# Two 64-row lanes in each expert block, an earlier first layer norm, and four shared steps moved ahead of the second mixture's blocks

**Profile.** How to read it: one execution, slowest core, us unless ns; L and a number is a source line. 1 busy time by engine, 2 the same in 40 slices (tenths; PEclk the granted TensorE clock), 3 DMA queues, 4 the chain that set the end, 5 groups by cost and what they waited for, 6 DMA issues and landing times.

```text
span 1365.4 us, 35668 instructions
## 1 busy us (share of the span) xinstructions
PE 1106.8 (81%) x14151; PEld 732.5 (54%) x14152; DVE 631.6 (46%) x2200; ACT 383.5 (28%) x1222; POOL 202.1 (15%) x375
## 2 busy tenths in 40 slices
PE   3878777787878777881999999999677767898898
PEld 1577777776777777630445444444233343465653
DVE  5655555555555555447122222225858865421225
ACT  2322222222222222210222222221177831133321
POOL 0000000000000000000111111114622200021222
PEclk7755555555555555565899999999889989999999
DMA  7000000000000000021544464464400040186644
GB/s 201 22 3 3 3 3 3 3 3 3 3 3 3 3 3 3 4 107 52 218 138 138 138 215 138 166 234 131 139 0 0 0 152 26 48 270 223 207 136 125
DMA packets 38810, 111.67 MB, mean 82 GB/s; under 512 B 6485, under 2 KB 6869, under 8 KB 35990
## 3 DMA queue, kind: packets, MB, share of 16 engines
q1 hardware_dynamic: 17366, 56.29, 12.3%
q0 software_dynamic: 10080, 33.04, 8.6%
q10 hardware_dynamic: 11232, 20.45, 4.0%
HBM read 82.99 MB, written 26.77 MB: 80 GB/s over the span
## 4 chain that ended last, share of the span: by engine, by line
PE 51%; DVE 21%; issue 13%; ACT 7%; DMA 4%; SPq 1%; POOL 1%; POOLq 0%; DVEq 0%; ACTq 0%
PE bank L1304 15%; PE bank L1167 9%; PE bank L1319 7%; PE bank L1188 4%; DMA work<-hid_d,tli 3%; PE bank L1238 3%; PE bank L1291 2%; PE bank L1178 2%; DVE encloc L506 2%; DVE xres L786 2%; ACT pact L1060 2%; PE bank L1144 2%; ACT prob L978 2%; ACT tg L981 2%; DVE gsum L557 1%
## 5 line engine op out<-in xcount | busy, mean ns | idle before, releaser
L1304 PE MATMUL bank<-region,work 128*128 x624 | 235.9, 522 | 4.6 <-POOLq L891 4.6
L1304 PEld LDWEIGHTS bank<-region,work 128*128 128x128 f32 x624 | 115.9, 196 | 82.5 <-issue 75.1
L1167 PE MATMUL bank<-va,th 128*16 128x2 f32 x4096 | 126.4, 167 | 20.9 <-ACT th L976 20.9
L1167 PEld LDWEIGHTS bank<-va,th 128*16 128x16 f32 x4096 | 119.3, 103 | 39.5 <-ACT th L976 37.9
L750 DVE SCALAR_TENSOR_TENSOR ga<-gth,bank 128x256 f32<-128x256 f32 (+1 forms) x78 | 28.7, 368 | 240.0 <-ACT gth L1027 240.0
L895 POOL DMA_INDIRECT work<-hid_d,tli x78 | 73.9, 948 | 417.4 <-PE bank L1291 226.1
L1144 PE MATMUL bank<-al,region 128*128 128x16 f16 x2080 | 115.8, 175 | 19.9 <-DVE al L553 19.0
L1319 PE MATMUL bank<-region,zT 128*128 x250 | 120.6, 594 | 1.2 <-DVE zT L757 1.2
L1144 PEld LDWEIGHTS bank<-al,region 128*128 128x128 f16 x2080 | 105.4, 104 | 29.1 <-DVE al L553 27.4
L1146 PE MATMUL bank<-al,region 128*128 128x16 f16 x2080 | 106.7, 174 | 0.0
L1146 PEld LDWEIGHTS bank<-al,region 128*128 128x128 f16 x2080 | 102.2, 104 | 0.0
(11 more groups left out here) (244 smaller groups left out, 1634.7 us busy)
## 6 DMA issues: line engine op xcount, KB each, us to landing
y_d<-work ACTq DMA_DIRECT2D x78, 256.0 KB, 2.1
region<-in_w SPq DMA_DIRECT2D x16, 1024.0 KB, 5.2
region<-in_w SPq DMA_DIRECT2D x32, 512.0 KB, 5.1
hid_d<-hid SPq DMA_DIRECT2D x16, 256.0 KB, 3.9
region<-in_w SPq DMA_DIRECT2D x16, 256.0 KB, 4.8
region<-in_s SPq DMA_DIRECT2D x3, 1024.0 KB, 4.8
xres<-in_x SPq DMA_DIRECT2D x8, 256.0 KB, 4.2
region<-comb_d SPq DMA_DIRECT2D x2, 1024.0 KB, 9.9
```

Of the source, the lines that this page charges most:

```text
L1167: ins = t.matmul(EB[0:B, 2 * u:2 * u + 2], th[:, u * B:(u + 1) * B], va2[:, :], start=False, stop=(u == NU - 1))
L1304: ins = t.matmul(bank[2 + b.par][x * TG:(x + 1) * TG, 0:2 * I], xgT[b.par][:, c, x * TG:(x + 1) * TG], up[:, bass.ds(at[x], 1), c, :].rear ...
```

**Timings so far.**

| what | value |
|---|---|
| time of the profiled execution | 1367.19 us |
| its span in the trace | 1365.4 us |
| PE busy | 1106.8 us (81% of the span) |
| DVE busy | 631.6 us (46%) |
| ACT busy | 383.5 us (28%) |
| chain that ended last | PE 51%, DVE 21%, issue 13%, ACT 7%, DMA 4% |
| line 1304 (up product), matmuls | 624 instructions, 235.9 us |
| line 1319 (down product), matmuls | 250 instructions, 120.6 us |
| line 895 (gather of a block's rows) | 78 issues |

**Task.**

```python
x = x + tanh(g_xattn[0]) * recurrent_attention(ctx, layernorm(x))   # 64 steps in sequence
x = x + tanh(g_ffn[0])   * mixture0(layernorm(x))                   # 16 experts, top 4, inner 256
x = x + tanh(g_xattn[1]) * attention(layernorm(x), ctx)
x = x + tanh(g_ffn[1])   * mixture1(layernorm(x))                   # 16 experts, top 2, inner 128

# both mixtures, as computed by their definition:
combine = sum over chosen experts of one_hot(expert) * normalised weight
h   = silu(x @ Wg[e].T) * (x @ Wu[e].T)
out = sum over e of combine[:, e] * (h @ Wd[e].T)  +  shared expert on every token
# the shared expert has inner size 256 in mixture0 and 512 in mixture1
```

**Change tried.** Each block of 128 rows now holds two lanes of 64 rows, and each lane has an expert of its own. An expert's last lane is padded to 64 rows, so there are at most 40 blocks in the first mixture and 24 in the second. The up and down products of a block are made as two products with 64 stationary columns each, lane 0 into partitions 0 to 63 of the bank and lane 1 into 64 to 127. Lane 0 reads the weights from their slot; the weights of lane 1 are first copied into a fixed place, the up weights by VectorE in four pieces a block, the down weights by ScalarE in one. Both mixtures have 5 weight slots; the loops over blocks are written out. Tables of the recurrence move into a shared region of SBUF to make room. In the second mixture 12 shared steps stand ahead of the blocks and 4 behind. At the front, the statistics of x and the first layer norm stand ahead of the scaling of the context table on VectorE, with the transposes and gate products on TensorE interleaved with the scale, and the loads they need are issued earlier.

```diff
-MOES = [Moe("f0", 256, 4, 1, 0, 3), Moe("f1", 128, 2, 2, 8, 4)]
+MOES = [Moe("f0", 256, 4, 1, 0, 5, 2), Moe("f1", 128, 2, 2, 12, 5, 2)]
...
-        self.NB = -(-(NTOK * top // TG + E - 1) // NS)
+        self.NS, self.TG = lanes, P // lanes
+        self.NB = -(-(NTOK * top // self.TG + E - 1) // lanes)
...
                 # VectorE, experts
+                def copy_up(n):
+                    at = v.value_load(slot[0:1, 2 * n + 1:2 * n + 2], min_val=0, max_val=mo.R)
+                    v.wait_ge(q("w_use"), n + 1)
+                    for c in range(HC):
+                        if n > 0:
+                            v.wait_ge(s["mx_up_mm"], HC * (mo.past + n - 1) + c + 1)
+                        v.tensor_copy(lane_up[m][:, c, :], wexp[m][0][:, bass.ds(at, 1), c, :].rearrange("p x n -> p (x n)")).then_inc(s["mx_up_rdy"], 1)
                 def step(b, first=False):
                     if not first:
                         outer(b.next(-1))
+                    if b.n + 1 < mo.NB:
+                        copy_up(b.n + 1)
                     inner(b)
...
                 # ScalarE, at the end of every block's step
+                def copy_down(n):
+                    at = c.value_load(slot[0:1, 2 * n + 1:2 * n + 2], min_val=0, max_val=mo.R)
+                    c.wait_ge(q("w_use"), n + 1)
+                    c.wait_ge(q("o_mm"), n + 4)
+                    c.copy(lane_down[m], wexp[m][1][:, bass.ds(at, 1), :, :].rearrange("p x c n -> p (x c) n")).then_inc(s["mx_down_rdy"], 1)
...
                 # TensorE, up product (the down product likewise)
                     for c in range(HC):
-                        for x in range(NS):
-                            ins = t.matmul(bank[2 + b.par][x * TG:(x + 1) * TG, 0:2 * I], xgT[b.par][:, c, x * TG:(x + 1) * TG],
-                                           up[:, bass.ds(at[x], 1), c, :].rearrange("p x n -> p (x n)"), start=(c == 0), stop=(c == HC - 1))
-                    ins.then_inc(q("h_mm"), 1)
+                        t.matmul(bank[2 + b.par][0:mo.TG, 0:2 * I], xgT[b.par][:, c, 0:mo.TG],
+                                 up[:, bass.ds(at, 1), c, :].rearrange("p x n -> p (x n)"), start=(c == 0), stop=(c == HC - 1))
+                        t.wait_ge(s["mx_up_rdy"], HC * (mo.past + b.n) + c + 1)
+                        t.matmul(bank[2 + b.par][mo.TG:P, 0:2 * I], xgT[b.par][:, c, mo.TG:P], lane_up[m][:, c, :],
+                                 start=(c == 0), stop=(c == HC - 1)).then_inc(s["mx_up_mm"], 1)
...
                 # TensorE, second mixture: shared steps ahead of the blocks
-                sh_step(8)
+                for n in range(8, mo.early + 1):
+                    sh_step(n)
...
             # VectorE, front: moved ahead of the reductions over ctxw
+            v.wait_ge(s["x_in"], 16 * NT)
+            for i in range(NT):
+                tile_stats(i)
+            layernorm_stats(1)
             for j in range(8):
                 v.wait_ge(s["cw_used"], j + 1)
                 ins = v.tensor_reduce(cabs[:, j:j + 1], ctxw[:, j, :], AX.X, ALU.max, apply_absolute_value=True)
...
-            v.wait_ge(s["x_in"], 16 * NT)
-            for i in range(NT):
-                tile_stats(i)
-            layernorm_stats(1)
-            layernorm_apply(1)
```

More of the change, by code:

```diff
@@ L42, with __init__ @@
 class Moe:
-    def __init__(self, tag, inter, top, shared, early, slots):
+    def __init__(self, tag, inter, top, shared, early, slots, lanes):
         self.tag, self.I, self.K, self.shared = tag, inter, top, shared
@@ L66, in next @@
         return Turn(self.j, self.c + d)
-MOES = [Moe("f0", 256, 4, 1, 0, 3), Moe("f1", 128, 2, 2, 8, 4)]
+MOES = [Moe("f0", 256, 4, 1, 0, 5, 2), Moe("f1", 128, 2, 2, 12, 5, 2)]
+MOES[0].past, MOES[1].past = 0, MOES[0].NB
 NEG = -1e30
@@ L150, in build, with aux @@
         comb = sb("comb", [P, A])
-        region = sb("region", [P, 3 * 4096])
+        region = sb("region", [P, 7 * 3072])
+        taken = [12288]
+        def aux(words):
+            taken[0] += words
+            assert taken[0] <= 7 * 3072
+            return region[:, taken[0] - words:taken[0]]
+        enc, encloc, pact, th = (aux(NU * B) for _ in range(4))
+        lys = aux(HC * 4 * HS).rearrange("p (c n) -> p c n", c=HC)
+        shist = aux((L + 1) * B).rearrange("p (l b) -> p l b", b=B)
+        ahist = aux(L * B).bitcast(F16).rearrange("p (l q b) -> p l q b", l=L, q=2)
+        ws, wsr = aux(P + 4 * HS), aux(P + 4 * HS)
+        cwh = aux(8 * NG).bitcast(F16).rearrange("p (k j n) -> p k j n", k=2, j=8)
+        ws3 = aux(3 * (P + 4 * HS) // 2).bitcast(BF16).rearrange("p (k n) -> p k n", k=3)
         tr_f = region[:, 4096:8192]
@@ L206, in weight_slots @@
                     view[:, :, up:size].rearrange("p r (c n) -> p r c n", c=inter // P))
-        wexp = [weight_slots(0, 3 + 1, 256), weight_slots(0, 4 + 1, 128)]
-        wshr = [weight_slots(9216, 1, 256), weight_slots(6144, 2, 256)]
+        wexp = [weight_slots(0, 5 + 1, 256), weight_slots(0, 5 + 1, 128)]
+        wshr = [weight_slots(15360, 1, 256), weight_slots(9216, 2, 256)]
+        lane_up = [region[:, 18432:18432 + HC * 2 * mo.I].rearrange("p (c n) -> p c n", c=HC) for mo in MOES]
+        lane_down = [region[:, 20480:20480 + mo.IC * H].rearrange("p (c n) -> p c n", c=mo.IC) for mo in MOES]
         xg = [work[:, i, :] for i in range(2)]
@@ L248, in build @@
         wk = sb("wk", [P, NT, KM])
-        NBH = NS * NBM
+        NBH = max(mo.NS * mo.NB for mo in MOES)
         ne = sb("ne", [P, E])
@@ L283, in build @@
         ap_ = [encloc, pact]
-        aT = [x[:, :].rearrange("p (c t) -> p c t", c=4) for x in (enc, th)]
+        aT = [x.rearrange("p (c t) -> p c t", c=4) for x in (enc, th)]
         arec = [sb(f"arec{i}", [P, P]) for i in range(2)]
@@ L302, in build @@
         qk_rdy v_rdy as_mm  smx_rdy am_rdy aexp_rdy at_mm aT_rdy ao_mm ao_used attb_mm att_x exp_in""".split()
+        names += "mx_xt_rdy mx_up_mm mx_up_rdy mx_down_rdy mx_th_rdy mx_z_rdy mx_zt_mm mx_zt_rdy".split()
         for mo in MOES:
-            names += [f"{mo.tag}_{n}" for n in """hid_st logit_mm  act_done route_oh pos_mm  place_rdy low_rdy hot_mm w_ok w_use
-            list_rdy eb_rdy w_in0 w_in1 w_in2 w_in3 xg_in0 xg_in1 xt_mm xt_rdy h_mm th_rdy  z_rdy zt_mm zt_rdy o_mm ob_rdy ob_st0 ob_st1
-            sw_in sh_mm sh_th sh_z sh_zt sh_ztr sh_o sh_x yg_in0 yg_in1 yg_in2 yg_in3 yg_in4 yg_in5 yg_used""".split() if n != f"w_in{mo.R}"]
+            names += [f"{mo.tag}_{n}" for n in """hid_st logit_mm  act_done route_oh pos_mm  low_rdy hot_mm w_ok w_use
+            list_rdy eb_rdy w_in0 w_in1 w_in2 w_in3 w_in4 xg_in0 xg_in1 xt_mm o_mm ob_rdy ob_st0 ob_st1
+            sw_in sh_mm sh_th sh_z sh_zt sh_ztr sh_o sh_x yg_in0 yg_in1 yg_in2 yg_in3 yg_in4 yg_in5 yg_used""".split()]
         s = {n: sem(n) for n in names}
@@ L313, in build @@
                   (bacol[0:A, :], a["ba"]), (bacol[A:P, :], a["ba"]), (wafT[:, :], a["wafT"]), (convp[:, PAD:PAD + KW], a["convw"])]
-        WLOADS = [(gsb[:, :], a["gsb"]), (lys[:, :, :], a["lysT"]), (ws[:, :], a["ws"]),
+        PRE = [(0, 0), (1, 0), (0, 1), (1, 1)]
+        WLOADS = [(gsb[:, :], a["gsb"]), (ws[:, :], a["ws"]),
                   (lens_i[:, :], a["lens"]), (lsyT[UP, :], a["lsyT"]), (gyb[:, :], a["gyb"]), (yyT[:, :], a["yyT"]),
@@ L330, in _ @@
                 sp.dma_start(xres[:, i, :], a["x"][i * P:(i + 1) * P, :]).then_inc(s["x_in"], 16)
+            sp.dma_start(lys[:, :, :], a["lysT"]).then_inc(s["lys_in"], 16)
+            for dst, src in WLOADS[:3]:
+                sp.dma_start(dst, src).then_inc(s["w_in"], 16)
             sp.wait_ge(s["comb_rdy"], 1)
             sp.dma_start(comb_d[0:KWP, :], comb[0:KWP, :]).then_inc(s["comb_st"], 16)
-            for dst, src in WLOADS[:3]:
+            for dst, src in WLOADS[3:6]:
                 sp.dma_start(dst, src).then_inc(s["w_in"], 16)
@@ L339, in _ @@
                 sp.dma_start(tr_f[half * T:(half + 1) * T, :], windows).then_inc(s["toep_in"], 16)
-            for dst, src in WLOADS[3:]:
+            for dst, src in WLOADS[6:]:
                 sp.dma_start(dst, src).then_inc(s["w_in"], 16)
@@ L351, in mixture @@
                 if m == 0:
-                    sp.wait_ge(s["yg_mm"], 1)
+                    sp.wait_ge(s["yg_mm"], 2)
                 else:
@@ L380, in mixture @@
                     weights(r)
+                for r in range(1, mo.R - 1):
+                    landed(r)
                 for r in range(mo.R, E):
-                    landed(r - mo.R + 1)
                     weights(r)
-                for r in range(E - mo.R + 1, E):
-                    landed(r)
+                    landed(r - 1)
+                landed(E - 1)
             mixture(0)
@@ L389, in _ @@
             for i in range(NT):
-                sp.wait_ge(s["f1_sh_x"], MOES[1].early + i + 1)
+                sp.wait_ge(s["f1_sh_x"], MOES[1].total - NT + i + 1)
+                sp.wait_ge(s["f1_yg_used"], MOES[1].K * (i + 1))
```

(139 more changed lines are left out.)

34 lines of the change are left out of this document (9 added, 25 removed).

**Predicted.** TensorE was taken to bound the first mixture's blocks. Gains of 29 + 30 + 8 + 10 = 77 us, less 3 us for routing tables, gave 1294 us; it predicted 1292 us, 1250 to 1335 eight times in ten.

**Effect.** Run time went down by 4.0%.

The changed kernel takes 1312.94 us, the median of four runs (1310.74 to 1314.84). The ratio to the kernel before is 0.960, with a 95% interval of 0.957 to 0.963, so it is faster by about 55 us. The profiled execution took 1312.60 us, with a span of 1310.8 us.

What follows compares the result with a forecast made beforehand.

Steps and rivals of the forecast that it cites:

- the moved shared steps: Second mixture: four shared steps of about 5.3 us move from tail to front, covering first gather and first weights, some 8 us.
- the forecast had 6.1: First mixture: estimated 6.1 us a block with two lanes, against 5.8 us a block before.
- 29 were forecast: First mixture: 40 blocks at 6.1 us, 244 us, against 47 at 5.8, 273 us: 29 us less.
- the 0.3 us in a block's pace: First mixture: estimated 0.3 us a block for the start of the second lane and its waits.
- The copies for lane 1: Each block: some 1.8 us on VectorE and 1 us on ScalarE by estimate, fitting beside 5.8 us of TensorE.
- 30 us less was forecast: Second mixture: 24 blocks at about 3.8 us, 91 us, against 121 us for 31 blocks: 30 us less.
- the 8 us: Second mixture's start: gain from moved shared steps covering the first gather and first weights, some 8 us.
- the earlier layer norm: Front: the statistics, which began at 24.5 us, begin earlier; 10 us gain.
- The longer routing: Routing: longer routing tables cost 3 us, taken off the sum of gains.
- 38 forecast: Second mixture to the end: 30 us from its blocks and 8 us from the cover by moved shared steps.
- its own sum of 1294 us: Whole kernel: gains of 77 us less 3 us for routing tables give 1294 us; the stated prediction was 1292 us.
- The way to the other side: Both mixtures: lanes run one after the other, adding about 206 and some 60 us, about 1530 us; slower by over 0.5%: 0.10.

**Why the prediction was right, and where it was not.**

The time fell from about 1368 to 1312.9 us. The forecast was 1292 us, with a range of 1250 to 1335. It had the blocks nearly right, and it missed in the moved shared steps and at the first mixture's start.

- **Main cause.** 78 blocks became 64, and a block costs TensorE almost what it did, because the products of the two 64-row lanes run at the same time in two halves of the array. In the first mixture a pair of narrow instructions starts every 0.43 us, as one wide instruction did before; the block's pace went from 5.81 to 6.10 us, where the forecast had 6.1. From the fourth block to the end of the blocks this gave 29.9 us (266.2 us before, 236.4 after); 29 were forecast. In the second mixture steady blocks give some 19 us more, and the lead at the end of the traces is 54.6 us. With all products of lane 0 put ahead of all of lane 1, which takes away only a part of that overlap, the block cost 7.87 us and the kernel 1400.2 us: slower than the kernel with 78 blocks. The Trainium skill, page "TensorE: Matmul & The Clock Gate", section "What picks the tile position", says that the column position of a product in the array must match the partition at which its output starts. Here the outputs start at partitions 0 and 64, and starts within 0.01 us of each other fit two different positions.
- **Right by luck: the 0.3 us in a block's pace.** The forecast put them down to the start of the second lane and its waits. The second lane starts with the first and does not wait in a steady block. The 0.3 us stand in the steps between narrow products and full-width transposes. The copies for lane 1, put at 1.8 us on VectorE and 1 us on ScalarE, took four times 0.43 us and 1.05 us a block and did fit beside TensorE's work, as forecast.
- **The step that failed: the moved shared steps.** The forecast said that four steps moved ahead cover the first gather and the first weights, some 8 us, and that the combine behind the blocks keeps about four steps of cover. The first half came true: compared with eight steps ahead, the blocks took 9.3 us less, and the four steps of 5.37 us delayed their start by 19.5 us, counted from the second mixture's finished list of rows, and not by 21.5. The second half failed: 21.5 us of steps left the tail, and it fell by only 9.6 us, from 49.6 to 40.0. From that list to the end the kernel took 153.2 us with twelve steps ahead and 152.5 with eight, so the move gained nothing.
- **Why the tail gave so little back.** VectorE works in its written order. With only four late steps, the first four output tiles have none, and their eight gathered rows stood in front of the next step's gate: ScalarE's tanh for it was done at 1280.2 us, the gate came at 1289.30, TensorE waited 8.78 us for it, and the next eight product instructions took 6.27 us in place of 3.60, at a granted clock of 0.53. With the gates placed earlier the tail fell from 40.0 to 34.6 us and the kernel to 1305.5 us. In that order the stretch from the second mixture's list to the end is 148.4 us, 4.1 less than with eight steps ahead, so there the move does pay.
- **A term that was missing: the first block's second expert.** With two lanes the first block of the first mixture needed a second expert, whose weights were asked for only after the first gathers and whose sign stood behind the requests for four experts. Its first product started at 651.39 us against 651.75 before, so a lead of 6.5 us was gone by the first block. With these weights requested when the list was ready, the first mixture's blocks ended 3.0 us earlier and the kernel took 1307.7 us.
- **Second mixture's blocks.** 30 us less was forecast, 38.1 measured (127.8 to 89.7 us, first transposes to first late step); the measured stretch holds the wait for the first weights, which the forecast had put into the 8 us. Steady blocks give 19 of the 38: 31 x 3.30 = 102 us before, 24 x 3.46 = 83 after. The rest are waits that went; with eight shared steps ahead 9.3 us came back, so about half of that was bought by the later start. Whether fewer gathers or the fifth weight slot took the other half no run shows.
- **Front and routing.** 10 us was forecast for the earlier layer norm, 8.7 measured at the first product of the recurrence. The longer routing was put at 3 us and took about 4: from the end of the layer norm ahead of it to the list the lead fell from 8.2 to 6.5 us in the first mixture and from 28.9 to 26.6 in the second.
- **The sum.** The forecast missed by 21 us. Of that, 10 us lie between the second mixture's list and the end (38 forecast, 54.6 - 26.6 = 28.0 measured) and 7 at the first mixture's start; 2 are the step from its own sum of 1294 us to 1292, for which it gave no reason. The way to the other side, lanes one after the other, was put at about 1530 us; its own terms, 1294 + 206 + 60, give 1560. No run here has the lanes wholly one after the other.

**What to carry to other kernels.**

Blocks padded to the height of the array can be split into lanes that share the array, if their narrow products go to different columns and stand next to each other in TensorE's order; look at the starts of the pairs in the timeline to see that they overlap. A piece of work moved from behind a stage to ahead of it delays that stage by its own length, and is worth what it covers there plus what the stretch it left really shrinks by: cost both, and read in every engine's written order what now stands where it stood. A block that needs two operands waits for the later one, so look at the first block when the requests are still one by one, and at what stands between a request and the sign that it has landed.

**What the hardware showed that was not expected.**

- With all products of lane 0 put ahead of all of lane 1, lane 1's first instruction started at 820.43 us, ahead of lane 0 instructions that stand earlier in the program and started at 820.85, 821.28 and 821.71 us. TensorE did not keep the order of starts between the two halves there. The Trainium skill, page "TensorE: Matmul & The Clock Gate", section "The mechanism", says that matmuls start and end in program order; the starts in this trace do not agree, and the block's pace, 7.87 us where twelve more slots of 0.43 us would give 11.3, does not either.
- The step between narrow and full products seems to have a price. In the changed kernel the weight loads of the transposes stood idle for 0.81 us behind the narrow products, where they stood for 0.24 and 0.29 us, in two parts, behind full ones before; the block is 0.3 us longer in all, with the same number of 0.43 us slots. The Trainium skill, page "TensorEngine Tiling (Array Packing)", section "Key Properties", says that a change of tiling mode drains the engine; these rows fit that, but no run here takes the change of mode away by itself.
- A stall of TensorE cost more than its own length. After the 8.78 us in the changed kernel's tail, eight instructions took 6.27 us in place of 3.60, at a granted clock of 0.53. With the gates earlier, the granted clock was 1.00 through a shorter stall of 3.86 us and 0.54 in the 3.5 us behind it, where four instructions took 3.50 us in place of 1.88.
